# Third attention of a four-layer decoder: two heads at once in the two row halves of TensorE, its V projections moved into the first feed-forward

**Trace summary.** The page is one execution under the profiler, slowest core; times in us unless marked ns, Lnnn a source line. Parts: engine busy times, 40 slices in busy tenths (PEclk is TensorE's granted clock), DMA queues, the critical chain, the costliest instruction groups (busy, mean ns, idle before and its releaser), DMA issues.

```text
span 368.5 us, 6389 instructions; the slowest of 8 cores (361.2 to 368.5 us)
## 1 busy us (share of the span) xinstructions
PE 337.2 (92%) x2362; PEld 207.1 (56%) x2362; DVE 213.2 (58%) x579; ACT 176.9 (48%) x358; POOL 104.8 (28%) x152
## 2 busy tenths in 40 slices
PE   7889998899889998999988999999789988899885
PEld 3335534336534447989843666666479954455363
DVE  4975654783488734545547466644531239896543
ACT  3125774672458854434354433444163524566351
POOL 3300392050211100981111564454146011000000
PEclk9977999999999999999998999999999999899999
DMA  7699972006780170000390000000330000000000
GB/s 161 164 169 369 257 274 69 4 15 153 160 346 2 30 167 6 1 2 0 107 349 2 2 0 2 0 2 0 103 108 0 3 0 3 0 2 3 0 2 15
DMA packets 10692, 28.09 MB, mean 76 GB/s; under 512 B 1627, under 2 KB 5284, under 8 KB 10276
## 3 DMA queue, kind: packets, MB, share of 16 engines
q1 hardware_dynamic: 10228, 26.83, 24.9%
q10 hardware_dynamic: 432, 0.85, 1.0%
HBM read 26.18 MB, written 1.44 MB: 75 GB/s over the span
## 4 chain that ended last, share of the span: by engine, by line
PE 65%; DVE 10%; issue 8%; ACT 7%; DMA 4%; POOL 3%; SPq 0%; POOLq 0%; DVEq 0%; ACTq 0%
PE ps L857 10%; PE ps L1242 8%; PE ps L872 7%; PE ps L433 5%; PE ps L1274 4%; PE ps L451 4%; PE ps L432 4%; PE ps L416 3%; PE ps L1220 2%; PE ps L1110 2%; DVE junk L619 2%; DVE sc L629 2%; DMA ks<-k_slots 2%; PE ps L114 2%; ACT pbuf L576 2%
## 5 line engine op out<-in xcount | busy, mean ns | idle before, releaser
L619 DVE CUSTOM_DVE_ANT_0 junk<-ps,masks 128x512 bf16<-128x512 f32 x64 | 41.2, 687 | 13.2 <-PE ps L416 12.9
L857 PE MATMUL ps<-xn,weights_a 128*128 128x256 f32 x192 | 44.5, 381 | 1.3 <-ACT xn L199 1.0
L576 ACT ACTIVATE pbuf<-ps 128x512 f32<-128x512 f32 x64 | 35.8, 595 | 19.9 <-PE ps L433 19.5
L433 PE MATMUL ps<-qs,ks 98*128 98x256 bf16 (+1 forms) x192 | 38.0, 287 | 1.1 <-ACT qs L559 0.5
L857 PEld LDWEIGHTS ps<-xn,weights_a 128*128 128x128 f32 x192 | 35.2, 190 | 5.9 <-ACT xn L199 1.2
L1320 ACT ACTIVATE pbuf<-ps 128x512 f32<-128x512 f32 x32 | 19.1, 597 | 36.3 <-PE ps L1242 36.3
L114 PE MATMUL ps<-identb 128*128 128x512 bf16 (+1 forms) x123 | 33.2, 390 | 2.5 <-DVE ps L1903 2.5
L1242 PE MATMUL ps<-weights_b,ks 128*128 128x256 f32 (+1 forms) x128 | 31.3, 388 | 0.0
L1345 POOL TENSOR_TENSOR sc<-pbuf 128x512 f32<-128x512 f32 x15 | 19.0, 1267 | 39.4 <-ACT pbuf L1320 39.2
L451 PE MATMUL ps<-pbuf,vs 128*9 128x256 f32 x384 | 28.2, 384 | 1.9 <-ACT pbuf L576 1.3
L1357 DVE TENSOR_REDUCE mx<-ps 128x1 f32<-128x512 f32 x32 | 20.6, 685 | 14.3 <-PE ps L1220 14.0
(11 more groups left out here) (250 smaller groups left out, 607.1 us busy)
## 6 DMA issues: line engine op xcount, KB each, us to landing
weights_a<-in_ffn_w SPq DMA_DIRECT2D x8, 512.0 KB, 12.0
weights_a<-in_ffn_w SPq DMA_DIRECT2D x2, 2048.0 KB, 12.2
ks<-k_slots SPq DMA_DIRECT2D x9, 384.0 KB, 6.7
wide<-in_wide_w SPq DMA_DIRECT2D x1, 2048.0 KB, 24.1
weights_b<-in_ffn_w SPq DMA_DIRECT2D x4, 512.0 KB, 24.7
weights_a<-in_ffn_w1a SPq DMA_DIRECT2D x4, 512.0 KB, 8.7
weights_a<-in_ffn_w1b SPq DMA_DIRECT2D x4, 512.0 KB, 9.8
k_slots<-kparts SPq DMA_DIRECT2D x9, 128.0 KB, 2.2
```

Of the source, the lines that this page charges most:

```text
L433: ins = pe.matmul(o, c.ks[0:R, h, kc * P:kc * P + P], c.qs[0:R, n, :], start=not extra, stop=True)
L576: act.activation(c.pT[g % 2][:, n % GROUP, 2 * hf:2 * hf + 2, :], scores, ACT.Exp).then_inc(s["exped"].sem, 1)
L619: dve.tensor_tensor_reduce(c.junk[:, k, :], c.ps[2 * (u % 2) + k][:, :], other[q], 1.0, -3.4e38, ALU.add, ALU.max, c.mx[:, q, n:n + 1]).th ...
L857: ins = pe.matmul(c.ps[i % 4][:, g * S:g * S + S], w[:, e, f * P:f * P + P], c.xnT[:, :], start=True, stop=True)
```

**Old kernel.**

| | before |
|---|---|
| time, median of 3 | 368.97 us (367.35 to 369.34) |
| profiled execution: time, span | 370.21 us, 368.5 us (core 5, the slowest; cores 361.2 to 368.5) |
| busy PE, PEld, DVE, ACT, POOL | 337.2, 207.1, 213.2, 176.9, 104.8 us |
| granted TensorE clock of core 5, of the eight cores | 0.977, 0.977 to 1.000 |
| third attention, first query projection to last addition to x | 188.16 to 263.69 us |
| busy PE, DVE, ACT, POOL from 220 to 252 us | 32.0, 17.8, 12.5, 16.4 of 32 us |
| one maximum over 512 keys (L1357), one inversion (L1368) | 685 ns, 1757 ns |
| one exponential of 128x512 (L1320), one copy of K (L1118) | 597 ns, 590 ns |
| two heads' value products (L1274), sums (L1303), output (L1286) | 2.02, 0.43, 0.64 us |
| bf16 copies of K on GpSimd (L1150), 64x512, 16 of them | 10.69 us |

**Task.**

```python
def _L2_xattn_ref(x, context, ln_gamma, ln_beta, w_q, w_kv, w_out, b_out, gate):
    ...                                        # NUM_HEADS 16, DIM_HEAD 64, SCALE 64 ** -0.5
    xn = _layernorm(x, ln_gamma, ln_beta)
    q = (xn @ w_q).reshape(B, SQ, NUM_HEADS, DIM_HEAD)
    kv = context @ w_kv
    k, v = jnp.split(kv, 2, axis=-1)
    k = k.reshape(B, SK, NUM_HEADS, DIM_HEAD)
    v = v.reshape(B, SK, NUM_HEADS, DIM_HEAD)
    scores = jnp.einsum('bqhd,bkhd->bhqk', q * SCALE, k)
    attn = jax.nn.softmax(scores, axis=-1)
    out = jnp.einsum('bhqk,bkhd->bqhd', attn, v).reshape(B, SQ, INNER)
    out = out @ w_out + b_out
    return out * jnp.tanh(gate[0])
```

**Patch.** K is stored unpadded, the two heads of a pair in the two halves of the 128 rows (8 blocks of 512 columns where there were 16). Leading scores and full scores of the two heads are issued in turn with operands of 64 rows each, in the two row halves of the array. The shift no longer is a row of the contraction: the maximum is split into two bf16 parts on VectorE, turned by TensorE (bf16), copied to rows by ScalarE, and taken off by a bf16 matmul of 512 columns per head and half of the keys, ahead of the scores in the same bank. The queries are copied by ScalarE alone. TensorE's list goes by pairs instead of heads. All V projections follow those of K in the first feed-forward; eight bf16 matmuls that only keep the array busy stand in the third and fourth norm. The bf16 copies of K are made by GpSimd right after the first feed-forward, eight of 128x512.

```diff
+    def tensor(self, pe):
+
         c, s = self.core, self.s
         pe.wait_ge(*c.wide_in.at(16))
         for p in range(HP):
-            wait(pe, s["k_odd"], p - 1)
-            pe.matmul(self.banks[p % 2][:, :], c.wkv[:, p * P:p * P + P], c.ctxT[:, :], start=True, stop=True).then_inc(s["k_mm"].sem, 1)
-
-    def tensor_v(self, pe, low):
-        c, s = self.core, self.s
-        pe.wait_ge(*s["k_odd"].at(HP))
-        for i in range(0, KC) if low else range(KC, 2 * KC):
-            wait(pe, s["v_cp"], i - 1)
+            wait(pe, s["ev"], p - 1)
+            pe.matmul(self.banks[p % 2][:, :], c.wkv[:, p * P:p * P + P], c.ctxT[:, :], start=True, stop=True).then_inc(s["mm"].sem, 1)
+        for i in range(2 * KC):
+            pe.wait_ge(*s["ev"].at(HP + i - 1))
             k, half = divmod(i, 2)
             pe.matmul(self.banks[i % 2][:, :], c.ctxT[:, k * P:k * P + P], c.wkv[:, INNER + half * 512:INNER + half * 512 + 512],
-                      start=True, stop=True).then_inc(s["v_mm"].sem, 1)
-
-    def scalar_k(self, act):
-        c, s = self.core, self.s
-        act.wait_ge(*s["zeroed"].at(1))
+                      start=True, stop=True).then_inc(s["mm"].sem, 1)
+
+    def scalar(self, act):
+        c, s = self.core, self.s
         for p in range(HP):
-            act.wait_ge(*s["k_mm"].at(p + 1))
-            act.activation(c.ks2[0:DW, 2 * p, :], self.banks[p % 2][0:DW, :], ACT.Copy).then_inc(s["k_even"].sem, 1)
-            act.activation(c.ks2[DW:P, 2 * p + 1, :], self.banks[p % 2][DW:P, :], ACT.Copy).then_inc(s["k_odd"].sem, 1)
-
-    def scalar_v(self, act, low):
-        c, s = self.core, self.s
-        for i in range(0, KC) if low else range(KC, 2 * KC):
-            act.wait_ge(*s["v_mm"].at(i + 1))
+            act.wait_ge(*s["mm"].at(p + 1))
+            act.activation(c.ks2[:, p, :], self.banks[p % 2][:, :], ACT.Copy).then_inc(s["ev"].sem, 1)
+        for i in range(2 * KC):
+            act.wait_ge(*s["mm"].at(HP + i + 1))
             k, half = divmod(i, 2)
-            act.activation(c.v2[k][:, half * 512:half * 512 + 512], self.banks[i % 2][:, :], ACT.Copy).then_inc(s["v_cp"].sem, 1)
-
...
+    def gpsimd(self, pool):
+
+        c, s = self.core, self.s
+        for p in range(HP):
+            pool.wait_ge(*s["ev"].at(p + 1))
+            pool.tensor_copy(c.k16[:, p, :], c.ks2[:, p, :]).then_inc(s["k16"].sem, 1)
...
-    def odd_queries(self, dve, b):
-        c, s = self.core, self.s
-
-        dve.wait_ge(*s["q16"].at(b + 1))
-        dve.tensor_scalar(self.qs2[DW:P, 4 * b + 1:4 * b + 4:2, :], c.ps[4 + b][DW:P, :].rearrange("p (h q) -> p h q", h=2),
-                          DW ** -0.5, None, ALU.mult).then_inc(s["q_odd"].sem, 1)
-
...
+    def leading(self, pe, u, q):
+
+        c, s = self.core, self.s
+        if q == 0 and u % 2 == 0:
+            pe.wait_ge(*s["q16"].at(u // 2 + 1))
+        wait(pe, s["maxed"], 2 * (2 * u + q))
+        for k in range(2):
+            r = slice(DW * k, DW * k + DW)
+            ins = pe.matmul(self.leads[k][:, :], c.q16[r, u, q * P:q * P + P], c.k16[r, u, :], start=True, stop=True)
+        ins.then_inc(s["s1"].sem, 1)
+
+    def shifts(self, pe, u):
+
+        c, s = self.core, self.s
+        pe.wait_ge(*s["m_ready"].at(u + 1))
+        if u == 0:
+            pe.wait_ge(*s["q_full"].at(1))
+        wait(pe, s["m_cp"], 2 * u)
+        for q in range(QC):
+            for k in range(2):
+                ins = pe.matmul(c.ps[5][DW * k:DW * k + 2, q * P:q * P + P], c.mparts[:, q, 2 * u + k, :], c.identb[:, :],
+                                start=True, stop=True, skip_group_check=True)
+        ins.then_inc(s["m_tr"].sem, 1)
+
+    def scores(self, pe, p, hf):
+
+        c, s = self.core, self.s
+        i = 2 * p + hf
+        if hf == 0:
+            pe.wait_ge(*s["m_cp"].at(2 * p + 2))
+            if p % 2 == 0:
+                pe.wait_ge(*s["q_full"].at(p // 2 + 1))
+        for k in range(2):
+            r = slice(DW * k, DW * k + DW)
+            wait(pe, s["exped"], 2 * i + k - 1)
+            pe.matmul(self.scored[k][:, :], self.minus[r, :], over(self.rows[r, p % 2, :], 2), start=True, stop=False, skip_group_check=True)
+        for kk in range(2):
+            kc = 2 * hf + kk
+            for k in range(2):
+                r = slice(DW * k, DW * k + DW)
+                ins = pe.matmul(self.scored[k][:, kk * S:kk * S + S], c.ks2[r, p, kc * P:kc * P + P], self.qs2[r, p, :], start=False, stop=True,
+                                skip_group_check=True)
+                if kk == 1:
                     ins.then_inc(s["s2"].sem, 1)
 
...
+    def tensor(self, pe):
+        c, s = self.core, self.s
+        self.project(pe, 1)
+        pe.wait_ge(*self.kv.s["k16"].at(HP))
+        self.leading(pe, 0, 0)
+        self.project(pe, 2)
+        self.leading(pe, 0, 1)
+        self.project(pe, 3)
+        keep_warm(c, pe, self.scored[1], 2, S)
+        self.leading(pe, 1, 0)
+        pe.wait_ge(*s["zeroed"].at(3))
+        keep_warm(c, pe, self.scored[1], 2, S)
+        self.shifts(pe, 0)
+        self.leading(pe, 1, 1)
+        keep_warm(c, pe, self.scored[1], 2, S)
+        for b in range(HP):
+            self.scores(pe, b, 0)
+            if b + 2 < HP:
+                self.leading(pe, b + 2, 0)
+            if b >= 1:
+                self.values(pe, b - 1, 0)
+            if b + 1 < HP:
+                self.shifts(pe, b + 1)
+            self.scores(pe, b, 1)
+            if b + 2 < HP:
+                self.leading(pe, b + 2, 1)
+            if b >= 1:
+                self.values(pe, b - 1, 1)
+            if b >= 2:
+                self.add_up(pe, b - 2)
+            if b >= 3:
+                self.out(pe, b - 3)
+        self.values(pe, HP - 1, 0)
+        self.add_up(pe, HP - 2)
+        self.values(pe, HP - 1, 1)
+        self.out(pe, HP - 3)
+        self.add_up(pe, HP - 1)
+        self.out(pe, HP - 2)
+        keep_warm(c, pe, self.scored[1], 6)
+        self.out(pe, HP - 1)
+
...
+        def shift_rows(u):
+            act.wait_ge(*s["m_tr"].at(u + 1))
+            for k in range(2):
+                r = slice(DW * k, DW * k + 2)
+                act.activation(self.rows[r, u % 2, :], c.ps[5][r, 0:S], ACT.Copy).then_inc(s["m_cp"].sem, 1)
+
+        def exponentials(p, hf):
+            if hf == 0:
+
+                wait(act, s["pv"], p - 1)
+                wait(act, s["halved"], 2 * (p - 1))
+            for k in range(2):
+                act.wait_ge(*s["s2"].at(4 * p + 2 * hf + k + 1))
+                act.activation(self.pT[p % 2][:, k, 2 * hf:2 * hf + 2, :], self.scored[k][:, :].rearrange("p (k q) -> p k q", k=2),
+                               ACT.Exp).then_inc(s["exped"].sem, 1)
+        for b in range(3):
+            self.leading_queries(act, b)
+            if b < 2:
+                self.queries(act, b)
+        act.wait_ge(*s["zeroed"].at(3))
+        shift_rows(0)
+        self.leading_queries(act, 3)
+        self.queries(act, 2)
+        self.queries(act, 3)
+        for p in range(HP):
+            exponentials(p, 0)
+            if p + 1 < HP:
+                shift_rows(p + 1)
+            exponentials(p, 1)
 
...
+        def maxima(u, q):
+            dve.wait_ge(*s["s1"].at(2 * u + q + 1))
+            for k in range(2):
+                h = 2 * u + k
+                dve.tensor_reduce(c.mx[:, q, h:h + 1], self.leads[k][:, :], AX.X, ALU.max).then_inc(s["maxed"].sem, 1)
+
+        def split(u):
+            dve.wait_ge(*s["maxed"].at(4 * u + 4))
+            m, parts = c.mx[:, :, 2 * u:2 * u + 2], c.mparts[:, :, 2 * u:2 * u + 2, :]
+            high = parts[:, :, :, 0:1].rearrange("p q n o -> p q (n o)")
+            dve.tensor_copy(high, m).then_inc(s["m_high"].sem, 1)
+            dve.wait_ge(*s["m_high"].at(u + 1))
+            dve.tensor_tensor(parts[:, :, :, 1:2].rearrange("p q n o -> p q (n o)"), m, high, ALU.subtract).then_inc(s["m_ready"].sem, 1)
+
+        def invert(p):
+            dve.wait_ge(*s["sum_mm"].at(p + 1))
+            wait(dve, s["un"], p)
+            dve.reciprocal(c.rec2[:, :], self.sums(p)).then_inc(s["rec"].sem, 1)
+
+        def normalise(p):
+            dve.wait_ge(*s["rec"].at(p + 1))
+            dve.wait_ge(*s["pv"].at(p + 1))
+            wait(dve, s["o_mm"], p - 1)
...
+        for u in range(2):
+            maxima(u, 0)
+            maxima(u, 1)
+            split(u)
+        for b in range(HP):
+            if b + 2 < HP:
+                maxima(b + 2, 0)
+                maxima(b + 2, 1)
+                split(b + 2)
+            if b == HP - 2:
...
+            if b >= 2:
+                invert(b - 2)
+                normalise(b - 2)
+
...
-                kv2.tensor_k(pe)
+                kv2.tensor(pe)
                 f0.tensor(pe)
                 kv3.tensor(pe)
                 kv3.tensor_v(pe)
@@ -1830,11 +1849,9 @@
                 keep_warm(c, pe, c.ps[7], 3)
                 at1.project(pe)
                 at1.tensor(pe)
```

(188 more changed lines are left out.)

23 lines of the change are left out of this document (10 added, 13 removed).

**Forecast.** TensorE was taken to bound the third attention. Gains of 14 (pairs), 3 (start) and 2 (norms) less 1.5 (end) and 3 (first feed-forward) were summed as 14.5 to 16 us less: 353.5 us, range 348 to 361.

**Outcome.** New time over old: 0.9869, so faster.

The changed kernel takes 363.46 us (median of 4, 363.16 to 364.56) against 369.15 us (367.35 to 369.39) for the kernel before; the ratio is 0.9869, with a 95% interval of 0.9826 to 0.9912. That is 5.7 us less, where 15.5 us less had been forecast. In some executions the cores of one die show a lower granted clock and take some per cent longer; ratios are formed without these.

A forecast was written before the change was run, and what follows sets the result against it.

The forecast's parts named there:

- score loop: Third attention, eight pairs of heads: each takes about 6.3 us, 1.8 less, so 14 us less in all.
- That TensorE bounds the third attention before the change: Third attention: TensorE is the limit at 8.07 us a pair of heads, VectorE and GpSimd about half busy.
- That row halves overlap in f32: Third attention: two row halves work at once, if not fully; a pair's full scores fall from 3.46 to 2.0 us.
- The rival: Third attention: f32 row halves do not overlap, weight loads taking 190 of 216 ns; pair 8.5 us, kernel 371; slower 0.06.
- VectorE needs about 5.4 us a pair, so it comes near but does not set the pace: Third attention: four maxima, an inversion, a scaling and two small operations stay within a pair's 6.3 us.
- The end loses about 1.5 us: End of the third attention: about 1.5 us more, since two inversions now follow the last exponential.
- The start, 3 us less, as the query copies leave VectorE's list: Start of the third attention: some 3 us less, as four query copies of 0.69 us leave VectorE.
- V out of the norms, 2 us less: Two norms: V's 3.5 us leaves the chain, the norm's own work fills most of that; 2 us less.
- The first feed-forward: about 3 us more: First feed-forward, 67.2 to 78.05: sixteen matmuls of 0.88 us replace eight and two evictions each, about 3 us more.
- The sum itself: Whole kernel: 14 + 3 - 1.5 + 2 - 3, given as 14.5 to 16 us less, so 353.5 us.

**Why the prediction came out wrong.**

- **Main cause of the measured outcome.** The kernel became 5.7 us faster (363.46 against 369.15 us, ratio 0.9869) because two heads now share TensorE's row halves: eight records of full scores take 0.86 us where they took 1.73, two of leading scores 0.22 where they took 0.43. That took 9.25 us out of the third attention's score loop. It did not become 15 us faster because the loop and its end then waited for VectorE. With TensorE's sums moved to the middle of each step and VectorE's inversion and scaling moved between the two pairs of maxima, and no work changed, the kernel took 0.9606 of the one before, and the third attention 5.7 us less on full-clock cores.
- **That TensorE bounds the third attention before the change: right.** The chain through its score loop is TensorE without a break.
- **That row halves overlap in f32: right, and mis-sized the safe way.** The prediction had a pair of heads at 6.3 us where it was 8.07, 14 us less over eight; with the lists reordered as above it is 6.26 us, and with a copy in place of the inversion, which leaves the division out, 6.10 us. Over the whole loop the reordered lists gave 12.82 us, as the first pair still waits for ScalarE's exponentials. The rival had said that weight loads of 190 ns would prevent the overlap and bring the kernel to 371 us; it fell. The Trainium skill, TensorEngine Tiling (Array Packing), "Key Properties", says that different tiles can load weights and multiply in parallel; the 0.86 us agrees.
- **"VectorE needs about 5.4 us a pair, so it comes near but does not set the pace": this step failed.** The work was sized well (20.67 us busy in 28, which is 5.1 a pair); what was missed is where it stands. The value products of a pair overwrite the bank that the scaling of two pairs back reads, and in the changed lists that scaling came after two maxima, the split and the inversion, of which the first needs the leading scores just issued. From the start of the leading scores until the value products could start took 4.5 us by way of VectorE; TensorE had 3.7 us of work in that time. So each full step took 6.96 us. The loop gave 9.25 us, not 14. Comparing busy times per pair could not show this; following one bank from its reader to its next writer would have.
- **"The end loses about 1.5 us": mis-sized, it lost 4.59.** The same order puts three inversions of 1.77 us behind the last scores, where the prediction counted two; one of them, and the value products that wait for it, should have been over. With the lists reordered the loss was 2.43 us.
- **The start, 3 us less, as the query copies leave VectorE's list: right** (2.54). Three of the four copies, 2.07 us, stood between the first maximum and the first full scores.
- **V out of the norms, 2 us less: right** (2.44).
- **"The first feed-forward: about 3 us more": mis-sized, it is 4.88.** The sixteen projections do run at 0.90 us each, but the routing transposes and the matmuls that only keep the array busy stand behind them in TensorE's list (1.3 us), where before they ran while ScalarE still copied K. Mixing the transposes in among the projections did not win it back (16.07 us against 16.10).
- **The sum itself.** The terms add up to 14.5 us less, so 354.5 us; the 353.5 us of the forecast have no term for the last microsecond.
- **What the sum left out: the clock.** With V's projections put back where they were, full-clock cores took 2.6 us less, and the kernel showed no gain: ratio 0.9866 against 0.9869, and 0.9612 against 0.9606 on top of the reordered lists. From 62 to 100 us, four cores of eight, then three of eight, had lost clock, and with V in the first feed-forward no core had, in five kernels. From the turning of the routing weights to the end, the slowest core with V put back took 292.9 us, a full-clock core 291.5, and the slowest core of the changed kernel 294.2. So the lost clock took back 1.4 of 2.6 us. For the slowest core moving V into the first feed-forward cost about 1.3 us in these profiles, near the 1 us net that the forecast has (3 more, 2 less), though both of its terms and the clock differ from it.
- **Still open.** The reordered lists gained 2.6 points of ratio, some 9.7 us, while full-clock cores show 5.7 us. The slowest cores of the two profiles differ by 8.9 us (362.5 and 353.6), and 3.1 of these lie before the first feed-forward's routing (68.34 and 65.22 us), where the two kernels do the same; the granted clock there, from 20 to 40 us, was 0.66 in one and 0.91 in the other. How much of such differences is chance was not measured.

On full-clock cores the terms compare so (us):

| term | forecast | measured | with the lists reordered |
|---|---|---|---|
| score loop | -14 | -9.25 | -12.82 |
| end | +1.5 | +4.59 | +2.43 |
| start | -3 | -2.54 | -2.55 |
| norms | -2 | -2.44 | -2.44 |
| first feed-forward | +3 | +4.88 | +4.88 |
| sum | -14.5 | -4.76 | -10.50 |

**What to carry to other kernels.**

When a rewrite makes the bounding engine a quarter faster, busy time per step of the others is not enough: take each buffer that is used in turn, and add up what must happen from the event that starts its reader's chain to its next writer, in the order of the lists. A long operation on a second engine belongs between two short ones whose inputs come at different times, and not behind all of them. Independent work that fills a gap costs less on cores that lose clock in the gap than on a full-clock core: here filling it cost about 1.3 us on the one and 2.6 us on the other.

**What the hardware showed that was not expected.**

- In f32 with 64 rows per operand, the two row halves work side by side even when one head's matmuls are all issued before the other's: eight records took 0.97 us so and 0.86 us with the heads taking turns, against 1.73 us for eight records of 65 or 128 rows. Issued one head after the other, the two heads' last records still signalled within 0.11 us of each other. What lets them do so was not looked into.
- Eight weight loads for the row halves took 0.85 us in all beside the 0.86 us of the eight matmul records, where eight loads of 65 rows had taken 1.70 us: the loads overlap as the matmuls do.
- The granted clock of an instant is 1.2 or 2.4 GHz, so 0.91 over 18 us means that a part of them ran at the lower level. With V's projections outside the first feed-forward and K unpadded, TensorE waits there for VectorE's search for the top tokens, and four (in the other profile three) of eight cores lost clock between 62 and 100 us. With V inside none did, in five kernels, and none did in the kernel before, whose K projections waited for two copies each. That V's matmuls keep the clock up is inferred from these counts; the kernel before shows that other work can do so too.
